# Both output products of a chunk side by side, a hold-aware ring of banks, and a new order on all engines

## The edit

Three things. Both output products of a chunk now stand next to each other on TensorE, `project_out(2 * i)` at the end of one step and `project_out(2 * i + 1)` at the start of the next, with nothing between; the projections of v and k that stood in the gap go ahead of them. A bank of the ring is no longer ranked by when it was taken alone, but by that number plus an allowance `HOLD` for the kind of use, and the one with the lowest sum is taken. The `for` lines of the steps are put in another order on all five engines, some a step earlier or later. No operation of any engine is changed.

```diff
+HOLD = {'mod_cols': 3, 'mod_gates': 3, 'nT0': 0, 'nT1': -1, 'q': 3, 'k': 1, 'v': 0, 'kT': 1, 'S': 2, 'gate': 0, 'n': 2, 'r': 2, 'ffn_k': 2, 'ffn': 1}
...
-        taken = [0] * RING
+        taken, takes = [0] * RING, [1]
...
-                    taken[n] = max(taken) + 1
+                    taken[n] = max(takes) + HOLD.get(what[0], 0)
+                    takes.append(max(takes) + 1)
...
@@ TensorE's steps
             for step in steps:
-                for g in due(step - 13, GC, LAST - 1):
-                    project_ffn_k(g)
-                for _ in due(step - 68, 1, 1):
-                    project_ffn_k(LAST - 1)
                 for i in due(step - 6, 1, NCHUNK - 1):
                     project_out(2 * i + 1)
                 for i in due(step - 5, 1, NCHUNK):
...
                 for g in due(step - 13, GC, LAST - 1):
                     project_r(g)
+                for g in due(step - 13, GC, LAST - 1):
+                    project_ffn_out(g)
                 for m in due(step + 4, 1, NCHUNK):
                     project_q(m)
-                for g in due(step - 13, GC, LAST - 1):
-                    project_ffn_out(g)
                 for i in due(step + 1, 1, NCHUNK):
                     project_v(i, 1)
                 for i in due(step - 4, 1, NCHUNK):
                     project_gate(2 * i)
+                for _ in due(step, 1, 1):
+                    mod_gates()
+                for i in due(step + 1, 1, NCHUNK):
+                    project_v(i, 0)
+                for g in due(step - 10, GC, LAST):
+                    transpose_n(g, 1)
                 for i in due(step - 4, 1, NCHUNK):
                     project_gate(2 * i + 1)
-                for _ in due(step, 1, 1):
-                    mod_gates()
+                for i in due(step + 2, 1, NCHUNK):
+                    project_k(i)
                 for g in due(step + 5, GC, NGROUP):
                     transpose_n(g, 0)
-                for g in due(step - 10, GC, LAST):
-                    transpose_n(g, 1)
+                for g in due(step - 12, GC, LAST - 1):
+                    project_ffn_k(g)
                 for i in due(step - 5, 1, NCHUNK - 1):
                     project_out(2 * i)
-                for i in due(step + 1, 1, NCHUNK):
-                    project_v(i, 0)
-                for i in due(step + 2, 1, NCHUNK):
-                    project_k(i)
...
@@ ScalarE's steps: v(i, 0) now between the two gates of a chunk
-                for _ in due(step + 8, 1, 1):
-                    split_w_v()
...
+                for _ in due(step + 6, 1, 1):
+                    split_w_v()
+                for i in due(step - 3, 1, NCHUNK):
+                    gate_silu(2 * i)
+                for i in due(step + 2, 1, NCHUNK):
+                    copy_v(i, 0)
...
@@ GpSimd's steps: rotate_q last but one, and one step earlier
-                for m in due(step + 6, 1, NCHUNK):
-                    rotate_q(m)
...
+                for m in due(step + 7, 1, NCHUNK):
+                    rotate_q(m)
...
@@ SyncE's steps
-                for i in due(step + 55, 1, NCHUNK):
-                    swap_v(i)
                 for i in due(step + 55, 1, NCHUNK):
                     swap_k(i)
                 for _ in due(step + 53, 1, 1):
                     store_gates()
+                for i in due(step + 55, 1, NCHUNK):
+                    swap_v(i)
...
```

More of the change, by code:

```diff
@@ L298, in free_heads @@
                     released[n] = (("n_O", i + 1),)
-                    taken[n] = max(taken) + 1
+                    taken[n] = max(takes)
                 held.clear()
@@ L568, in _ @@
                     project_gate(2 * i)
+                for _ in due(step, 1, 1):
[4 more added lines that the diff above has]
+                    transpose_n(g, 1)
                 for i in due(step - 4, 1, NCHUNK):
                     project_gate(2 * i + 1)
-                for _ in due(step, 1, 1):
-                    mod_gates()
+                for i in due(step + 2, 1, NCHUNK):
+                    project_k(i)
                 for g in due(step + 5, GC, NGROUP):
                     transpose_n(g, 0)
-                for g in due(step - 10, GC, LAST):
-                    transpose_n(g, 1)
+                for g in due(step - 12, GC, LAST - 1):
+                    project_ffn_k(g)
                 for i in due(step - 5, 1, NCHUNK - 1):
                     project_out(2 * i)
-                for i in due(step + 1, 1, NCHUNK):
-                    project_v(i, 0)
-                for i in due(step + 2, 1, NCHUNK):
-                    project_k(i)
+                for _ in due(step - 67, 1, 1):
+                    project_ffn_k(LAST - 1)
+                for i in due(step - 1, 1, 2, 1):
+                    free_heads(i)
                 for i in due(step - 1, 1, 4, 3):
-                    free_heads(i)
-                for i in due(step - 1, 1, 2, 1):
                     free_heads(i)
@@ L766, in _ @@
                     split_w_g()
-                for _ in due(step + 8, 1, 1):
-                    split_w_v()
                 for i in due(step, 1, NCHUNK):
                     square(i, 0)
-                for _ in due(step + 2, 1, 1):
-                    scale_norm()
                 for i in due(step, 1, NCHUNK):
@@ L785, in _ @@
                 for i in due(step - 3, 1, NCHUNK):
-                    gate_silu(2 * i)
-                for i in due(step - 3, 1, NCHUNK):
                     gate_silu(2 * i + 1)
-                for i in due(step + 2, 1, NCHUNK):
-                    copy_v(i, 0)
                 for g in due(step - 11, GC, LAST - 1):
                     act_k(g)
+                for g in due(step + 6, GC, NGROUP, 1):
+                    round_h(g)
+                for _ in due(step + 1, 1, 1):
+                    round_w_k()
+                for g in due(step + 7, GC, NGROUP, 1):
+                    norm_apply(g, 0)
                 for g in due(step - 8, GC, LAST):
                     norm_apply(g, 1)
[L795 to L798, removed]
                 for i in due(step + 2, 1, NCHUNK):
@@ L804, in _ @@
                     scale_head(2 * i + 1)
+                for _ in due(step, 1, 1):
+                    scale_norm()
+                for g in due(step - 9, GC, LAST):
+                    round_mix(g)
             act_k(LAST - 1)
@@ L1070, in _ @@
             for step in steps:
-                for b in due(step - 6, CB, B):
-                    ffn_weights(b)
                 for g in due(step + 8, GC, NGROUP, 1):
                     norm_stats(g, 0)
-                for i in due(step - 6, 1, NCHUNK - 1, NCHUNK - GC):
-                    last_gate(2 * i + 1)
+                for g in due(step - 12, GC, LAST):
+                    split_mix(g)
+                for b in due(step - 7, CB, B):
+                    ffn_weights(b)
                 for g in due(step - 11, GC, LAST):
                     mix_shift(g)
+                for g in due(step - 9, GC, LAST):
+                    norm_stats(g, 1)
                 for i in due(step, 1, NCHUNK):
@@ L1086, in _ @@
                     sum_squares(i, 1)
+                for i in due(step - 5, 1, NCHUNK - 1, NCHUNK - GC):
+                    last_gate(2 * i + 1)
+                for _ in due(step - 4, 1, 1):
+                    split_w_k()
                 for i in due(step, 1, NCHUNK):
                     add_state(i)
+                for g in due(step - 13, GC, LAST - 1):
+                    ffn_product(g)
+                for _ in due(step, 1, 1):
+                    mod_gates()
                 for m in due(step + 4, 1, NCHUNK):
                     rotate_q(m)
[L1091 to L1094, removed]
                 for _ in due(step + 4, 1, 1):
@@ L1106, in _ @@
                     residual(g)
[L1107 to L1112, removed]
             last_heads(0)
@@ L1226, in _ @@
             for step in steps:
[L1227 to L1230, removed]
+                for _ in due(step - 4, 1, 1):
+                    gate_weights(0, 1)
+                for g in due(step + 7, GC, NGROUP, 1):
+                    low_h(g)
+                for b in due(step - 2, CB, B, 1):
+                    gate_weights(b, 1)
+                for i in due(step + 4, 1, NCHUNK):
+                    rotate_k(i)
+                for i in due(step - 2, 1, NCHUNK - 1):
+                    gate_head(2 * i)
                 for g in due(step - 11, GC, LAST - 1):
                     ffn_out(g)
-                for m in due(step + 6, 1, NCHUNK):
-                    rotate_q(m)
[L1235 to L1246, removed]
                 for i in due(step - 2, 1, NCHUNK - GC):
@@ L1250, in _ @@
                     head_rstd(i)
+                for _ in due(step + 4, 1, 1):
+                    split_w_g()
                 for b in due(step - 1, CB, B, 1):
                     gate_weights(b, 0)
+                for g in due(step - 6, GC, LAST):
+                    norm_rstd(g, 1)
```

(16 more changed lines are left out.)

## The computation

```python
ga = (2 * (ga >= 0) - 1) * jnp.maximum(jnp.abs(ga), 0.25)      # gb the same
h = _layernorm(x) * (1 + ca) + sa
# attention: q, k = rotary(h Wq), rotary(h Wk);  v = h Wv;  g = h Wg
scores = jnp.einsum('bhtd,bhsd->bhts', q, k) * D ** (-0.5)
scores = scores * decay[None]            # causal, gamma_h ** (t - s)
o = jnp.einsum('bhts,bhsv->bhtv', scores, v)
o = (o - mean) * jax.lax.rsqrt(var + EPS)      # per head
o = (o * gn_weight + gn_bias) * jax.nn.silu(g)
x = x + ga * jnp.einsum('btc,oc->bto', o, Wo)
h = _layernorm(x) * (1 + cb) + sb
# ffn: h_prev is h one token earlier
r = jax.nn.sigmoid((mu_r * h + (1 - mu_r) * h_prev) @ W_r.T)
k_act = jnp.square(jax.nn.relu((mu_k * h + (1 - mu_k) * h_prev) @ W_k.T))
x = x + gb * r * (k_act @ W_v.T)
```

## The kernel as it stood

| | |
|---|---|
| time, median of 3 | 761.41 us (760.25 to 762.11) |
| profiled execution | 763.29 us, its span 761.5 us |
| TensorE (PE) busy | 734.5 us, 96% |
| TensorE weight load (PEld) busy | 645.9 us, 85% |
| VectorE (DVE) busy | 600.1 us, 79% |
| GpSimd (POOL) busy | 586.4 us, 77% |
| ScalarE (ACT) busy | 457.5 us, 60% |
| granted TensorE clock, mean | 0.991 |

### Profiler output for the unedited kernel

One profiled execution on the slowest core, in us unless ns is written; L12 is line 12 of the kernel. 1 busy time (PEld: TensorE's weight loads), 2 busy tenths in 40 slices (PEclk: granted clock), 3 DMA queues, 4 the chain that ended last, 5 costly groups with the idle time before them and its releaser, 6 DMA issues.

```text
span 761.5 us, 29079 instructions
## 1 busy us (share of the span) xinstructions
PE 734.5 (96%) x12093; PEld 645.9 (85%) x12093; DVE 600.1 (79%) x1273; ACT 457.5 (60%) x889; POOL 586.4 (77%) x641
## 2 busy tenths in 40 slices
PE   5788999999999999999999999999999999999996
PEld 3567888898888889888888889888888888888875
DVE  6877687879879787887978788797887878787545
ACT  4255656666666566657556665655656565656664
POOL 3748777897878887798878978788877977777651
PEclk9799999999999999999999999999999999999999
DMA  9422222112123122222312212231321222122100
GB/s 327 126 52 51 44 43 51 31 37 58 26 47 72 41 54 50 44 51 43 72 40 61 43 40 55 51 71 23 72 46 41 58 44 57 24 58 43 37 15 28
DMA packets 66402, 42.46 MB, mean 56 GB/s; under 512 B 38232, under 2 KB 55904, under 8 KB 66272
## 3 DMA queue, kind: packets, MB, share of 16 engines
q1 hardware_dynamic: 65552, 39.81, 22.4%
q10 hardware_dynamic: 720, 0.80, 0.3%
HBM read 11.22 MB, written 4.20 MB: 20 GB/s over the span
## 4 chain that ended last, share of the span: by engine, by line
PE 91%; DVE 3%; ACT 1%; issue 1%; DMA 1%; POOL 1%; SPq 0%; DVEq 0%; POOLq 0%; ACTq 0%
PE ring L308 52%; PE outs L308 14%; PE O_E L308 13%; PE ring L323 8%; PE O_O L308 2%; PE ring L347 2%; DMA N<-in_w_qkT 1%; DMA k_odd<-rot_k 1%; POOL gn_rstd L1183 0%; DVE N L961 0%; POOL y L1190 0%; DVE swapped L910 0%; DVE turned L905 0%; ACT y L729 0%; ACT normed L624 0%
## 5 line engine op out<-in xcount | busy, mean ns | idle before, releaser
L1190 POOL TENSOR_TENSOR y<-y,gate 128x512 f32<-128x512 f32 x123 | 154.9, 1280 | 25.2 <-ACT y L676 25.1
L308 PEld LDWEIGHTS outs<-wo_gated,y 128*128 128x128 f32 x992 | 127.7, 191 | 10.1 <-POOL y L1190 1.6
L1173 POOL TENSOR_TENSOR rot_k<-rot_k,sin_k 128x256 f32<-128x256 f32 x128 | 108.4, 867 | 34.7 <-DVE sin_k L927 34.7
L308 PE MATMUL outs<-wo_gated,y 128*128 128x128 f32 x992 | 131.3, 275 | 1.1 <-POOL y L1190 1.0
L1183 POOL TENSOR_TENSOR gn_rstd<-gn_var,minus_half 128x8 f32<-128x8 f32 x64 | 105.3, 1645 | 5.0
L954 DVE TENSOR_REDUCE gn_sum<-N 128x4 f32<-128x512 f32 x118 | 75.4, 681 | 40.8 <-ACT N L664 40.8
L1167 POOL TENSOR_TENSOR qT<-qT,swapped 128x512 f32<-128x512 f32 x64 | 83.0, 1297 | 19.9 <-DVE swapped L910 19.6
L676 ACT ACTIVATE y<-ring,gn 128x512 f32<-128x512 f32 x126 | 90.9, 776 | 4.8 <-PE ring L323 4.8
L637 ACT ACTIVATE v_odd<-ring 128x512 f32<-128x512 f32 x64 | 38.3, 598 | 91.5 <-PE ring L308 91.5
L934 DVE TENSOR_TENSOR A<-ring,consts 128x256 f32<-128x256 f32 x128 | 47.9, 416 | 51.0 <-PE ring L308 50.9
L948 DVE TENSOR_TENSOR S<-ring,S 128x512 f32<-128x512 f32 x112 | 76.9, 686 | 8.9 <-PE ring L308 6.9
(11 more groups left out here) (167 smaller groups left out, 2105.1 us busy)
## 6 DMA issues: line engine op xcount, KB each, us to landing
v<-v_odd SPq DMA_DIRECT2D x128, 128.0 KB, 2.3
k_odd<-rot_k SPq DMA_DIRECT2D x128, 64.0 KB, 2.2
X<-in_x SPq DMA_DIRECT2D x16, 256.0 KB, 3.3
out<-X SPq DMA_DIRECT2D x15, 256.0 KB, 3.1
key_tables<-in_const SPq DMA_DIRECT2D x7, 256.0 KB, 8.3
rotary_q<-in_const_q SPq DMA_DIRECT2D x2, 512.0 KB, 8.5
gates<-stored_rows SPq DMA_DIRECT2D x8, 128.0 KB, 3.2
N<-in_w_qkT SPq DMA_DIRECT2D x1, 512.0 KB, 5.0
```

Source lines behind the costliest of these rows:

```text
L308: return e.matmul(o, lhsT, rhs, start=start, stop=stop, skip_group_check=True)
L1173: done = e.tensor_tensor(turned[:, n, :, :], turned[:, n, :, :], sin[:, n, :, :], op)
L1190: e.tensor_tensor(y[:, n % NY, :], y[:, n % NY, :], gate[:, n % 2, :], ALU.mult).then_inc(sem["y"])
```

## A guess before measuring

The prediction took TensorE to bound the kernel. It put 3 us of gain on fewer fp32r/plain f32 trips and 0.5 us on the start, none on the end, and forecast 758.0 us, range 752.5 to 762.5.

## Timing with the edit

New time over old: 0.9979, so close to no change.

The kernel with the change took 759.59 us (median of 20 runs, 758.11 to 762.2), the kernel before 761.23 us beside it. The ratio is 0.9979, with a 95% interval of 0.9969 to 0.9989. The gain is real and small: 1.6 us, a little under half of the 3.4 us that was forecast.

A forecast was written before the change was run, and what follows sets the result against it.

The forecast's parts named there:

- The round trip f32r to f32 and back costs about 0.05 us, one trip per step less gives 3 us: TensorE's steps: output products join the next step's transposes, saving one 0.05 us trip per step over about 60 steps, 3 us.
- TensorE is busy 200 of 200 us, so another order can only save switches or add waits: Stretch from 300 to 500 us: TensorE fully busy, so reordering only saves its switches between matmul kinds or adds waits.
- Six projections in a row could make TensorE wait for a bank; readers of 0.5 to 0.6 us against 0.7 us for a projection speak against it: Ring banks on TensorE: waits of 0.12 us per step would cost 7 us, giving about 765 us; slower overall had 0.15.
- The end keeps its order: End of the kernel: its order was claimed to stay as before; no gain or loss was put on it.
- 0.5 us at the start, from the odd keys: First 60 us: SyncE sends the turned odd keys ahead of the values, against a 2.7 us wait; unsure gain of 0.5 us.

## Review

### Why the prediction was right in direction and wrong in size

**The main cause.** The gain of 1.6 us (761.23 to 759.59 us) is 2.2 us won in the steady part, less 1.1 us lost at the end; some 0.6 us of gain is left over for the start and the last steps, less than runs of one kernel differ (758.11 to 762.2 us for the changed one). The steady gain comes from PSUM banks: before, the transposes of k got, in 33 of 52 steps (30 of the 48 in the steady stretch), the bank that VectorE was just reading k out of, and TensorE waited 0.06 to 0.11 us each time. With every order left as it was and only the banks chosen so that this doesn't happen, the kernel took 757.63 us against 761.37 us, and its steady stretch of 48 chunks took 535.36 us, as in the changed kernel (535.23 us; 537.42 us before). In the changed kernel two things keep the wait away. The output products put between k and the transposes give VectorE 0.9 us more: with the products moved and the old ring rule left, the transposes still got that bank in 30 of 48 steps and took 0.89 us all the same, where they had taken 0.95 to 1.00. And with the allowances they get that bank in 6 of 48 steps only. What the allowances are needed for is another wait, the one for q that the new order brings.

**"The round trip f32r to f32 and back costs about 0.05 us, one trip per step less gives 3 us": wrong, and this is the step that failed.** The trip is TensorE's way from fp32r matmuls to plain f32 ones and back. Its price was a difference of three numbers, and the term taken off for the product itself was too small: 0.107 us for a record was borrowed from transposes. In a run of output products the starts lie 0.112 us apart (1.88 - 0.98 = 0.90 us for eight). An output product alone took 0.82 us plus 0.08 us at the first fp32r matmul behind it, 0.90 us as well. With the products put side by side and nothing else changed, products and projections took 3.27 instead of 3.28 us: the trip costs 0.01 us. The steady gain came out at 2.2 us by another mechanism, so its closeness to 3 us is luck.

**"TensorE is busy 200 of 200 us, so another order can only save switches or add waits": wrong in what it left out.** It could also take away waits that the profile doesn't show. A matmul is recorded 0.39 us long where the next starts after 0.23 us, and transposes 0.22 us long start every 0.06 us, so a short wait leaves the busy time whole. The Trainium skill, page "Perfetto Trace Analysis", section "Identifying the Most-Contended Engine", warns that the busy share of matmuls is no good measure of how near TensorE is to its limit; this trace agrees, with 200.00 us busy in 200 us before and after, while the same 48 chunks took 537.42 and 535.23 us.

**"Six projections in a row could make TensorE wait for a bank; readers of 0.5 to 0.6 us against 0.7 us for a projection speak against it": the danger was real and the argument against it wrong.** What counts isn't how long a reader works but how late it comes to it, and the late reader was VectorE, not ScalarE. VectorE ended its reading of q 3.1 us after the last matmul of q began, and the old rule hands this bank out again after five takes. Side by side alone took 771.8 us; the whole new order with the old ring rule took 782.3 us. In the steady part the allowances of the change keep q's bank out for seven takes or more, and with them the wait is gone. They are fitted to the order: with the products side by side, these allowances and the other orders of before, the kernel took 775.8 us, as k then got the bank of a gate that ScalarE read late.

**"The end keeps its order": wrong, 1.1 us.** TensorE's last products kept theirs, but GpSimd's addition of the feed-forward result had moved behind the gating of a head. In the steady part this costs nothing (48 chunks took 535.20 us with the addition put back, 535.23 without). Near the end it delays the chain to the mixed keys, and VectorE's second pass over delta then runs beside a GpSimd product and takes 1.84 us instead of 0.75. TensorE waits 0.9 us there, where it did not wait before. With the addition put back ahead of the gating, the wait went and the end was 0.7 us shorter. The other 0.4 us stays open; ScalarE's modulation for the feed-forward part, which now stands behind a gate, still ended 0.8 us later than before.

**"0.5 us at the start, from the odd keys": not settled.** TensorE's wait of 2.7 us for the turned odd keys is gone, and the one for VectorE's reading of k has grown from 1.0 to 4.4 us. TensorE's waits in the first 120 us add up to 18.2 us before and 17.3 us after. The first 60 us ran at a granted clock of 0.91 and 0.94 in the two profiles, which is enough to blur this.

### What to carry to other kernels

On an engine that shows no idle time, compare starts and not busy times: take a mark that recurs in each step, list the distances between the starts of the pieces, and look for a piece that has two lengths; each of those is a wait inside a pipelined instruction. In a ring of PSUM banks, ask for each take who read this bank last and when, against the engine's own queue of work; the order of the work and the rule of the ring have to be chosen together, as new orders with the old rule cost 10 and 21 us here, and the new rule with mostly old orders 15. And measure the price of a switch from two runs of the same instruction, one long and one short, before building a sum on it.

### What the runs showed of the hardware that was not expected

Going from three fp32r matmuls of 512 columns to eight records of plain f32 and back costs 0.01 us. A VectorE pass with two SBUF inputs beside a GpSimd product of 1.27 us took 1.84 us instead of 0.75 where the two began together; where the pass had a lead of 0.42 us it kept its 0.75 us and the product took 1.46 us. Where TensorE's next bank was left by its reader only just in time, two groups of transposes together grew by 0.06 to 0.11 us, and the busy time stayed at 100%. One move in one engine's order, by one or two places, cost between nothing (the addition on GpSimd, in the steady part) and nearly 13 us (the modulation ahead of a gate on ScalarE, 771.56 against 758.91 us), although VectorE, GpSimd and ScalarE had 16, 17 and 36% of the steady stretch to spare in the changed kernel (200 us less 167.92, 165.02 and 127.06).
